# New homes for attention buffers and a new order of work where the first feed-forward stage meets attention

## The diff under test

Three things are changed together. The attention buffers (the weights W, the values with ones V1, the sums O, the operand buffers 3 and 4) get other places in memory, so they wait for other things of stage a. In the last unit of stage a the rotation of the queries and their low parts go from VectorE to GpSimd, the rotation of the keys and the high and low parts go into group 0 of stage b, and the projections are placed in halves behind the narrow maxima. The transposed maxima are sent ahead of the operand loads and stores, ten wide maxima instead of eight stand ahead of the first score, the order of group 0 is another one, and filler matmuls are added (21 in `fill`, 16 ahead of the first scores, 3 in the last group).

```diff
-FILL = [*range(HALF), "turn", *range(HALF, MT - 2 * CARRY)]
+FILL = [*range(HALF), "turn", *range(HALF, HALF + 10)]

-FIRST = ("mssmssmmmmwsmsswsmsosswwtsmmmmsmsssmmmmwwmmsmsmsmm"
-         "ssmmsssmossswsmssmssssmmsstwwssmmsswwssmmswsmssmss")
+FIRST = ("wwmsmssssmmssmsosmwmmmtmmmsmmsssmmswmsmsmmmsssmwm"
+         "sswsssommssswssmswtsssmssmswssmswmssswsmmsswssms")

-TAIL_AT = {"stats": 0, "norm": 3, "hi": 7, "out_q": 8, "out_k": 8, "lo": 8, "out_v": 9, "turn": 10, "rs": 10,
-           "project_q": 12, "group_1": 13, "rotate_q": 13, "project_k": 14, "rotate_k": 14, "hi_q": 15,
-           "project_v": 15, "lo_q": 17, "lo_k": 18, "hi_k": 21}
+TAIL_AT = {"stats": 0, "rs": 0, "group_1": 0, "norm": 3, "turn": 11, "hi": 11, "lo": 12, "project_q0": 16, "project_q1": 16,
+           "out_q": 16, "project_k0": 19, "rotate_q": 19, "out_k": 20, "project_k1": 21, "project_v0": 23, "project_v1": 25,
+           "out_v": 25, "spread_v": 25}
+FILLERS = {4: 9, 8: 7, 11: 3, 12: 2}
+SPARE_ROWS = 4
+SPARE = {21: 1, 22: 3, 24: 1, 26: 2, 27: 2, 28: 1, 62: 1, 64: 1, 66: 1}
-SPARE = {21: 1, 22: 3, 24: 1, 26: 2, 27: 2, 28: 1}
...
+        m.W = [weights(b, 0)]
...
-        operands(b)
-        operands(b)
-        c.X = [token_tiles(c0, f"Xc{h}") for h in range(2)]
+        m.W += [weights(b, n) for n in (1, 2)]
+        m.V1 = [with_ones(b, g) for g in range(2)]
+        m.O = [sums(b, n) for n in (1, 0)][::-1]
...
-        m.V1 = [b.take(f"V1{g}", [P, KT, HG, 2 * DK]) for g in range(2)]
+        m.W.append(weights(b, 3))
...
-        m.W = [b.take(f"W{n}", [P, HG, 512]) for n in range(SLOTS)]
-        m.O = [b.take(f"O{n}", [P, S]) for n in range(2)]
+        operands(b)
+        operands(b)
+        c.X = [token_tiles(c0, f"Xc{h}") for h in range(2)]
...
     # rotate
-        for e in range(2):
+        for e in halves:
...
     # pool_tail
+                "rotate_q": lambda p: self.rotate(pool, own, 0, p, s.rot_q),
+                "rotate_k0": lambda p: self.rotate(pool, own, 1, p, s.rot_k, (0,)),
+                "rotate_k1": lambda p: self.rotate(pool, own, 1, p, s.rot_k, (1,)),
+                "lo_q": lambda p: self.split_lo(pool, 0, p),
...
     # fill
+            filler(FILLERS.get(place, 0))
...
     # pe_wait_small_bank
         if place == 0:
+            pe.wait_ge(self.a.acc_set, 2 * UNITS)
+        if place == 2:
             pe.wait_ge(self.a.v_out, 2 * UNITS)
-            pe.wait_ge(self.a.acc_set, 2 * UNITS)
...
     # sp_step_b
-        if g < ALL_GROUPS - 3:
+        if g == 0:
+            self.sp_load_qk(sp, 2)
+            for t in range(2):
+                self.sp_store_qk(sp, UNITS - 1, t)
+        if g == 1:
+            self.sp_load_qk(sp, 3)
+            self.sp_wait_projected(sp, UNITS - 1)
+        if 0 < g < ALL_GROUPS - 3:
             self.sp_load_qk(sp, g + 3)
...
+    def pool_ones(self, pool, own, n):
+
+        a = self.a
+        if n == 0:
+            pool.wait_ge(a.v_ready, 2 * UNITS)
+        else:
+            pool.wait_ge(a.rot_q, 2 * UNITS)
+            pool.wait_ge(a.rot_k, 2 * UNITS)
+        own.done(pool.memset(self.mem.V1[n][:], 1.0))
         own.wait()
...
     # pool_step_b, behind the mask of a diagonal row
-                if r == 3 and g == 0:
-                    self.pool_group_2(pool, own)
-                if r == 3 and 0 < g <= ALL_GROUPS - BUFFERS:
-                    self.pool_rows_again(pool, own, g - 1)
-                if r == 3 and g + 1 < ALL_GROUPS:
-                    self.pool_spread_v(pool, g + 1)
+                self.pool_behind(pool, own, tail, g, r)
+
+    def pool_behind(self, pool, own, tail, g, r):
+
+        if g == 0:
+            for stage in {0: ("rotate_k0",), 1: ("rotate_k1",), 3: ("lo_q",), 5: ("lo_k",)}.get(r, ()):
+                tail[stage](UNITS - 1)
+            if r == 10:
+                self.pool_ones(pool, own, 1)
+                self.pool_spread_v(pool, 1)
+        if g == 1 and r in (3, 5):
+            pool.wait_ge(self.a.qk_stored, 128 * UNITS)
+            self.pool_rows(pool, own, 3 if r == 3 else 4)
+        if 0 < g <= ALL_GROUPS - BUFFERS and r == (9 if g == 1 else 3):
+            self.pool_rows_again(pool, own, g - 1, g * self.b.diag + sum(q[3] for q in self.b.plan[:r + 1]))
+        if 0 < g < ALL_GROUPS - 1 and r == (7 if g == 1 else 3):
+            self.pool_spread_v(pool, g + 1)
...
     # act_step_b
+                if g == 0 and h == HG - 1 and r in (1, 3):
+                    tail["hi_q" if r == 1 else "hi_k"](UNITS - 1)
...
     # pe_score
+        if g == 0 and r < SPARE_ROWS:
+            self.pe_filler(pe, self.small_bank("score", row), 1)
...
     # program, sync engine, behind the last step of the first stage
+            self.sp_load_maxima(sp, 0, 0)
             self.sp_load_qk(sp, 1)
-            self.sp_store_qk(sp, UNITS - 1, 0)
             self.sp_store_v(sp, UNITS - 1)
-            self.sp_load_maxima(sp, 0, 0)
-            self.sp_store_qk(sp, UNITS - 1, 1)
-            self.sp_wait_projected(sp, UNITS - 1)
-            self.sp_load_qk(sp, 2)
...
     # program, tensor engine
-                      lambda g, j: self.pe_turn_maxima(pe, g, j))
+                      lambda g, j: self.pe_turn_maxima(pe, g, j), lambda n: self.pe_filler(pe, b.psS[1], n))
...
     # program, vector engine
-            self.fill(self.dve_tail(dve, own_a), lambda g, item: self.dve_max(dve, own_b, g, item), lambda g, j: None)
+            tail = self.dve_tail(dve, own_a)
+            tail.pop("rotate_q")
+            self.fill(tail, lambda g, item: self.dve_max(dve, own_b, g, item), lambda g, j: None)
```

More of the change, by code:

```diff
@@ L147, in score_plan @@
     return [(j, kt, max(0, kt - 4 * j) * P, kt >= 4 * j) for j in range(2) for kt in KEY_TILES[j]]
-FIRST = ("mssmssmmmmwsmsswsmsosswwtsmmmmsmsssmmmmwwmmsmsmsmm"
-         "ssmmsssmossswsmssmssssmmsstwwssmmsswwssmmswsmssmss")
+FIRST = ("wwmsmssssmmssmsosmwmmmtmmmsmmsssmmswmsmsmmmsssmwm"
+         "sswsssommssswssmmswtsssmssmswssmswmssswsmmsswssms")
 STEADY = ("mssmsssmsmswwtsmsmsmommmssmmswwsmssmmmmsssmwsmms"
@@ L260, in operands @@
             m.K.append(arena.take(f"Kop{len(m.K)}", [P, PAIRS, S], FR))
+        weights = lambda arena, n: arena.take(f"W{n}", [P, HG, 512])
+        with_ones = lambda arena, n: arena.take(f"V1{n}", [P, KT, HG, 2 * DK])
+        sums = lambda arena, n: arena.take(f"O{n}", [P, S])
         at, b, c0 = (Arena(nc, keep.at) for _ in range(3))
@@ L284, in place @@
         m.xn2 = token_tiles(at, "xn2")
-        operands(b)
-        operands(b)
-        c.X = [token_tiles(c0, f"Xc{h}") for h in range(2)]
[L288 to L293, removed]
+        m.W += [weights(b, n) for n in (1, 2)]
+        m.V1 = [with_ones(b, g) for g in range(2)]
+        m.O = [sums(b, n) for n in (1, 0)][::-1]
+        assert at.at == b.at
         at, b = Arena(nc, at.at), Arena(nc, at.at)
@@ L297, in place @@
         a.acc.append(token_tiles(at, "acca1"))
-        m.V1 = [b.take(f"V1{g}", [P, KT, HG, 2 * DK]) for g in range(2)]
+        m.W.append(weights(b, 3))
         assert at.at == b.at
-        at, b = Arena(nc, at.at), Arena(nc, at.at)
+        at, b, c0 = (Arena(nc, at.at) for _ in range(3))
         m.raw = [[at.take(f"raw{t}{e}", [P, UNIT]) for e in range(2)] for t in range(2)]
@@ L311, in place @@
         a.xn = token_tiles(at, "xna")
-        m.W = [b.take(f"W{n}", [P, HG, 512]) for n in range(SLOTS)]
-        m.O = [b.take(f"O{n}", [P, S]) for n in range(2)]
-        c.xn = token_tiles(b, "xnc")
-        assert b.at <= at.at
+        operands(b)
+        operands(b)
+        c.X = [token_tiles(c0, f"Xc{h}") for h in range(2)]
+        self.sums = H * (DK + 1)
+        self.whole, self.rest = self.sums // P, self.sums % P
+        m.OT = [c0.take(f"OT{h}", [P, self.whole + 1, UNIT]) for h in range(2)]
+        m.attn = token_tiles(c0, "attn")
+        m.aT = turned_parts(c0, "aT")
+        assert b.at == c0.at
+        c.xn = token_tiles(c0, "xnc")
+        assert c0.at <= at.at
         psum = lambda n: self.ctx.enter_context(nc.psum_tensor(n, [P, BANKS, 512], F32))
@@ L721, in turn, with project @@
                 self.turn(pe, s, s.ln2.xn, 2 + pair, pair, s.turned2)
-        def project(p, t):
+        def project(p, t, ends=(0, 1)):
             if p == 0:
@@ L728, in project @@
                 pe.wait_ge(s.lo2, 2 * p + 2)
-            for e in range(2):
+            for e in ends:
                 if t == 1:
@@ L734, in project, with project_v @@
                            lambda a, k: m.x2T[a][:, k, :]).then_inc(s.qk_ready, 1)
-        def project_v(p):
-            for pair in range(2):
+        def project_v(p, pairs=(0, 1)):
+            for pair in pairs:
                 pe.wait_ge(s.qk_out, p * 4 + 3 + pair)
@@ L744, in project_v @@
                 ins.then_inc(s.v_ready, 1)
+        halves = {f"project_{n}{e}": lambda p, t=t, e=e: project(p, t, (e,)) for t, n in enumerate("qk") for e in range(2)}
```

(48 more changed lines are left out.)

## The program it belongs to

```python
x = x + 0.5 * _L0_ffn_ref(_layernorm(x), Wg, We, be)     # 8 experts, the top 2 with softmax gates
x = x + _L0_attn_ref(_layernorm(x), Wq, bq, Wk, bk, Wv, bv, Wo, bo, token_positions)
x = x + 0.5 * _L0_ffn_ref(_layernorm(x), Wg, We, be)

# _L0_attn_ref, 16 heads of 16 values, 1024 tokens
Q, K, V = (split_heads(t) for t in (x @ Wq.T + bq, x @ Wk.T + bk, x @ Wv.T + bv))
Q, K = _rope(Q, pos), _rope(K, pos)
scores = jnp.einsum('bhqd,bhkd->bhqk', Q, K) * scale
scores = jnp.where(causal, scores, NEG_INF)
attn = jnp.einsum('bhqk,bhkd->bhqd', jax.nn.softmax(scores, axis=-1), V)
return concat(attn) @ Wo.T + bo
```

## Where the time went without the edit

| what | value |
|---|---|
| time, median of 3 runs | 562.36 us (561.15 to 588.02) |
| time of the profiled execution | 559.05 us |
| its span, slowest core | 557.3 us (cores 553.0 to 557.3) |
| TensorE matmul busy | 513.5 us, 92% |
| VectorE busy | 439.2 us, 79% |
| ScalarE busy | 257.1 us, 46% |
| GpSimd busy | 189.8 us, 34% |
| mean granted TensorE clock, this core | 0.958 |
| share of the chain of waits on TensorE, VectorE, GpSimd | 66%, 17%, 4% |

### Profiler output for the unedited kernel

How to read it: one execution, slowest core, us unless ns; L and a number is a source line. 1 busy time by engine, 2 the same in 40 slices (tenths; PEclk the granted TensorE clock), 3 DMA queues, 4 the chain that set the end, 5 groups by cost and what they waited for, 6 DMA issues and landing times.

```text
span 557.3 us, 8585 instructions; the slowest of 8 cores (553.0 to 557.3 us)
## 1 busy us (share of the span) xinstructions
PE 513.5 (92%) x2890; PEld 338.1 (61%) x2890; DVE 439.2 (79%) x1245; ACT 257.1 (46%) x593; POOL 189.8 (34%) x244
## 2 busy tenths in 40 slices
PE   1789999999967889999999999999999899999997
PEld 1567888888845444544444444445344678788885
DVE  4598998787867987998999989898423788787865
ACT  3531452422324147786878787878575231213000
POOL 7112455181785444342424213131134021302111
PEclk9999999999958588998999999999998999999999
DMA  7810206058766668260917171014000220201010
GB/s 169 236 39 16 61 20 208 1 153 138 219 172 94 197 88 116 37 100 23 186 33 109 32 106 21 4 23 150 17 14 6 55 79 5 73 0 39 1 48 28
DMA packets 28844, 43.41 MB, mean 78 GB/s; under 512 B 4280, under 2 KB 20512, under 8 KB 28032
## 3 DMA queue, kind: packets, MB, share of 16 engines
q1 hardware_dynamic: 28416, 42.76, 34.9%
q0 software_dynamic: 384, 0.10, 0.1%
HBM read 25.58 MB, written 16.91 MB: 76 GB/s over the span
## 4 chain that ended last, share of the span: by engine, by line
PE 66%; DVE 17%; POOL 4%; ACT 3%; issue 3%; DMA 3%; SPq 1%; POOLq 0%; DVEq 0%; ACTq 0%
PE ps_upper L495 20%; PE ps_lower L495 15%; DVE ps_lower L1223 9%; PE ps_upper L1362 9%; PE ps_upper L1346 9%; PE ps_lower L1332 7%; DMA rawE<-in_L_ffn_We_dram 2%; POOL Qop L1146 2%; ACT W L1287 2%; PE ps_lower L483 1%; PE ps_lower L1442 1%; PE ps_upper L483 1%; POOL V L1169 1%; DVE mx L1223 1%; DVE rot L896 1%
## 5 line engine op out<-in xcount | busy, mean ns | idle before, releaser
L1223 DVE CUSTOM_DVE_ANT_0 ps_lower<-ps_lower,mask 128x128 f32<-128x128 f32 (+7 forms) x256 | 186.9, 788 | 29.3 <-PE ps_lower L1332 28.1
L1287 ACT ACTIVATE W<-ps_upper 128x512 f32<-128x512 f32 (+3 forms) x384 | 160.6, 500 | 55.6 <-PE ps_upper L1346 54.5
L1332 PE MATMUL ps_lower<-Kop,Qop 64*128 64x512 f32 (+2 forms) x384 | 112.5, 409 | 12.0 <-DVE mx L1223 9.9
L1346 PE MATMUL ps_upper<-Qop,Kop 64*128 64x512 f32 (+2 forms) x384 | 115.3, 424 | 1.8 <-DMA Qop<-mT 1.0
L1206 POOL TENSOR_SCALAR_AFFINE_SELECT W<-W 128x512 f32<-128x512 f32 x64 | 40.6, 635 | 163.4 <-ACT W L1287 163.4
L495 PE MATMUL ps_lower<-We,xTa 128*128 128x512 f32 x384 | 94.4, 400 | 0.4 <-DVE We L428 0.4
L1346 PEld LDWEIGHTS ps_upper<-Qop,Kop 64*128 64x128 f32 x384 | 58.9, 188 | 57.5 <-ACT W L1287 47.7
L495 PE MATMUL ps_upper<-We,xTc 128*128 128x512 f32 x384 | 92.8, 398 | 0.0
L1362 PE MATMUL ps_upper<-W,V 128*32 128x512 f32 (+3 forms) x768 | 82.4, 519 | 1.3 <-ACT O L1261 0.4
L1332 PEld LDWEIGHTS ps_lower<-Kop,Qop 64*128 64x128 f32 x384 | 61.7, 197 | 34.2 <-DVE mx L1223 26.8
L495 PEld LDWEIGHTS ps_lower<-We,xTa 128*128 128x128 f32 x384 | 71.9, 190 | 17.5 <-DVE We L428 1.1
(11 more groups left out here) (142 smaller groups left out, 572.8 us busy)
## 6 DMA issues: line engine op xcount, KB each, us to landing
q_split<-part SPq DMA_DIRECT2D x16, 256.0 KB, 3.0
k_split<-part SPq DMA_DIRECT2D x16, 256.0 KB, 3.3
Qop<-q_split SPq DMA_DIRECT2D x16, 256.0 KB, 6.4
Kop<-k_split SPq DMA_DIRECT2D x16, 256.0 KB, 7.4
rawE<-in_L_ffn_We_dram SPq DMA_DIRECT2D x8, 256.0 KB, 9.2
x<-acca SPq DMA_DIRECT2D x4, 512.0 KB, 3.0
v<-V SPq DMA_DIRECT2D x4, 512.0 KB, 4.6
Qop<-q_split SPq DMA_DIRECT2D x16, 128.0 KB, 7.0
```

The lines of the kernel that those rows point to most:

```text
L1223: dve.tensor_tensor_reduce(tile, tile, m.mask[:, S - w:S], 1.0, LOWEST, ALU.add, ALU.max, m.mx[:, column:column + 1]).then_inc(s.maxed, 1)
L1287: act.activation(m.W[r % SLOTS][:, HEADS[h], c0:512], self.small_bank("score", row * HG + h)[:, c0:512], ACT.Exp, scale=float(DK) ** -0.5) ...
L1332: ins = pe.matmul(s.psM[:, to:to + cols], m.Q[n][half_of(h), item // HALF, h % PAIRS, qt % 4 * P:(qt % 4 + 1) * P], m.K[n][half_of(h), h % ...
L1346: pe.matmul(self.small_bank("score", row)[:, c:512], K[half_of(head), head % PAIRS, kt * P:(kt + 1) * P], Q[half_of(head), j, head % PAIRS ...
```

## Measured

Change in run time: +2.3%.

| | before | after |
|---|---|---|
| time, median | 561.75 us (4 runs) | 572.12 us (4 runs, 571.27 to 578.17) |
| ratio to before, 95% interval | | 1.0234 (1.0197 to 1.0272) |
| span of the profiled execution, slowest core | 557.3 us | 570.4 us |
| spans of the eight cores | 553.0 to 557.3 us | 560.1 to 570.4 us |
| TensorE waits for transposed maxima, each core, from 150 us | 0 to 1.9 us | 9.8 to 14.1 us |

The kernel became slower by 2.3%, where 550 us was forecast.

The account below looks back on a forecast made before the run. Around the join of feed-forward and attention it saw no engine full for long, with VectorE's path delaying the first score. Gains 11 + 4.9 + 1 minus costs 4 and 2, about 11, or 12.5 with some idle time, gave 550 us, range 543 to 559.

Parts of the forecast that it names:

- The early start: Start of attention: VectorE's idle time and query rotation leave its path; negation near 167 us, first score near 180, 11 us earlier.
- GpSimd's rotation: Query rotation moved to GpSimd, among the masks the first weighings need, steps up to 1.74 us: a cost of 2 us.
- The clock won back: TensorE, 190 to 200 us: keeping the higher clock where 9.7 busy us ran at 0.50 gives back up to 4.9 us.
- The fillers' price: 40 filler matmuls of 0.26 us, 10 us; 21 fall in waits, 16 at first scores and three at end cost about 4.
- The claim that later groups keep what is won: Attention groups after the start: they keep TensorE full, so what is won stays; no cost was given.
- strongest way to the other side: GpSimd's rotation holds back masks, then stores, and the clock drops in these waits: 575 us; slower by over 2% had 0.05.
- 1 us and 1.5 us: Small gains in the sum: an unexplained 1 us, and some idle time around 200 us going, lifting about 11 to 12.5.

## Review

### Why the prediction was wrong

**Main cause.** The change won about 10 us at the start of attention and lost about 10 us twice. First, SyncE issued 16 operand loads (queries and keys of the groups 3 and 4 of attention) and five stores ahead of the transposed row maxima that the scores of group 2 need at once, and TensorE waited 9.8 to 14.1 us for these maxima, depending on the core; before, 1.9 us or less. Spreading these loads, so that each group issues the 8 of one operand buffer, behind the maxima, took these waits away and the ratio to before from 1.0234 to 1.0063 (1.7 points, 9.6 us). Second, 16 fillers (matmuls whose result nobody reads) stood ahead of the first 16 score matmuls, where TensorE was the limit. Taking them out alone gave 1.0042 (1.9 points, 10.8 us). With both undone the kernel took 554.41 us, ratio 0.9878, which is 1.2% faster than before.

**The early start: right.** The prediction took VectorE's idle time of 160 to 170 us and the query rotation off the path, and put the first score near 180 us. It came at 180.35 us instead of 190.78 us on core 5, and the negated maxima of the first half at 166.33 us, forecast near 167, instead of 177.42 us. GpSimd's rotation, priced at 2 us, cost less: from 180 to 215 us TensorE's weight loads waited for GpSimd's masks twice on this core, 1.0 us in all.

**The clock won back: wrong on the cores that set the time.** The prediction kept TensorE's higher clock from 190 to 200 us, where it had been at the lower level, and counted up to 4.9 us for it. On core 5, the slowest, the granted clock was 1.00 in each 10 us from 150 to 180 us, where it had been 0.79, 0.52 and 0.99. Then it fell near 183 us, after 10 us in which TensorE had been busy for 8.70, and stayed at 0.50 to about 208 us with TensorE busy for every microsecond. Cores 2 and 3 had the same 25 us at 0.50, and these three cores had the longest spans (567.1 to 570.4 us, the others 560.1 to 565.0 us). The other five had 0.73 to 0.80 in these 25 us. From 175 to 215 us they had 0.83, more than any core of the kernel before (0.56 to 0.74): there some of the clock was won back. The Trainium skill, "TensorE: Matmul & The Clock Gate", section "Part 1: The HAM clock gate", says that activity releases the throttle. The trace agrees only in part, since on three cores 25 us with TensorE always busy passed at the lower level (1.2 GHz).

**The fillers' price: a term that was mis-sized.** The prediction took 0.26 us for one filler, from projection matmuls at the higher clock, and put the 16 ahead of the scores and three others at about 4 us; by its own price 19 of them are 4.9 us. At the lower clock, each behind another kind of matmul, one took 0.72 us in the chain, and the 16 together took 10.6 us on core 5. Removing them gave back 10.4 to 10.8 us. Ahead of the first scores TensorE had no wait left for them to fill.

**The claim that later groups keep what is won: wrong, and the largest miss.** The prediction took it that the later groups keep TensorE full, and gave this step no cost; it cost 9.6 us. It read the change of SyncE's program as an improvement, the maxima of group 0 ahead of loads, and did not follow the same program into group 1. There the new homes hold: buffers 3 and 4 lie over the rotation's memory, are cleared only in group 1, and their two loads of 8 transfers then come in one pile ahead of the next maxima. The prediction's strongest way to the other side gave 575 us, near the 572.12 us measured, but by masks and stores held back on GpSimd; the mechanism was another one. The Trainium skill, "DMA: Bandwidth & Descriptors", section "Anatomy of one DMA — SWDGE (gpsimd) path", states that a semaphore wait happens on the issuing sequencer before dispatch. That section describes transfers issued by GpSimd, and this trace shows the same for SyncE's: it stood from 233 to 239 us at buffer 3's semaphore, and the maxima, ready at 240.57 us, stood behind 21 transfers in its program and were issued at 252.35 us.

**The sum.** The gap (9.6 us), the fillers' price (10.6 us for the 16 instead of 4.2) and the clock (up to 4.9 us) are about 21 of the 22 us between 550 and 572.12 us. This is a rough estimate, since the fillers also bear on the clock. The prediction also had 1 us and 1.5 us in its sum for which it named no row; no run here shows them.

**Position and traffic.** With the maxima of group 2's first half moved ahead of the pile, the second half was caught behind it, with eight more loads issued right behind: 4.3 to 8.1 us of wait, a landing of 15.51 us for a transfer of 4 KB. With eight of the 16 loads ahead of the first half, the wait was 1.1 to 5.7 us. So the position in SyncE's program sets when the small transfer is issued. That the loads in flight set how long it takes then fits all these landings, but loads ahead and loads behind were not varied one by one. Spreading the loads treats both.

**What stays open.** With both losses undone the kernel reached 554.41 us and not 550 us: four cores still wait 2.2 to 6.0 us for DMA, which a better place for the late loads may remove; this wasn't tried. What the 21 fillers between the narrow maxima and the three in the last group bring or cost by themselves wasn't tried either. That they hold the clock from 150 to 180 us is only read from the traces, in which the order of the projections differs too. The new homes, the new order of group 0 and the moved rotation were not run one by one either. That buffers 3 and 4 cannot be cleared earlier in their new homes is read from the kernel, and why the low clock lasted on three cores and not on the other five stays open.

### What to carry to other kernels

When a buffer's new home delays the moment at which it may be loaded, follow the issuing engine's program past that load: whatever small, urgent transfer stands behind it waits for the semaphore, for the issues and for the traffic. Give bulk loads one slot per round, behind the urgent transfers, rather than catching up in one pile. Put filler matmuls only where TensorE waits, and price them by what they take where they will stand: 13 of the 16 ahead of the first scores ran at the lower clock, at 0.72 us each, and not at 0.26 us.

### What the runs showed of the hardware that was not expected

- TensorE's clock stayed at its lower level while the engine was continuously busy: on cores 2, 3 and 5 at 0.50 from 183 to 208 us, with 25.0 busy us in these 25. In the same execution, from 175 to 215 us, the mean granted clock was 0.83 on five cores and 0.62 to 0.66 on these three, with TensorE busy 36.8 to 39.1 us on all. Without the 16 fillers ahead of the scores it was 0.70 to 0.79 on all eight.
- A transfer of 4 KB landed 10.24 us after its issue behind 16 loads of 128 to 256 KB, and in another run 15.51 us after it, with 16 such loads ahead and eight more issued right behind.
- The cores differ in the same program: the wait for the same maxima was 9.8 us on core 6 and 14.1 us on core 1. With the loads spread and no score fillers the spans of one execution ran from 540.0 to 555.9 us; in the profiled execution of the kernel before they lay within 4.3 us of each other, in others of its executions within up to 11 us.
